# Layer 2's second pass: the spread segment mask in one PSUM buffer, the softmax norm in PSUM

### Which function is being tuned?

```python
msg = jax.nn.softmax(en * r_feat * alpha, axis=-1)     # (E, 2 heads, 32), over the 32 features
g_agg = jax.ops.segment_sum(msg, dst, num_segments=n)
g_sum = jnp.sum(g_agg, axis=1)                         # over the 2 heads
rst = (feat + g_sum) @ W1 + b1
```

### What does the change do?

ScalarE's spread mask gets one buffer in PSUM (banks 0 to 3) in place of two in SBUF. It is written for block b + 1 once the scan of block b is done, ahead of the copy of b's sums; block 0's mask is written before the pass. `l2_cont` gets T zeros at its end, since a mask is now also written for block 32, which no scan reads. The norm and its reciprocal stand in PSUM, two buffers as before.

```diff
-        l2_goes_on = [take(T * F, F, T) for _ in range(2)]
-        l2_norm = [take(2 * T, T, 2) for _ in range(2)]
-        l2_cont = take(C)
+        l2_cont = take(C + T)
...
+        l2_goes_on = half(0, F * T).rearrange("p (f t) -> p f t", t=T)
+        l2_norm = [half(4 + q, 2 * T).rearrange("p (t h) -> p t h", h=2) for q in range(2)]
...
+            def spread_mask(b):
+
+                act.activation(l2_goes_on, bc(l2_cont[:, bass.ds(b * T, T)], [P, F, T], 1), ACT.Copy)\
+                   .then_inc(L2["goes_on_ready"], 1)
+
             def turn_sums(b, r, i):
 
                 q = r % 2
-                act.activation(l2_goes_on[q], bc(l2_cont[:, bass.ds(b * T, T)], [P, F, T], 1), ACT.Copy)\
-                   .then_inc(L2["goes_on_ready"], 1)
                 act.wait_ge(L2["msg_free"], b + 3)
+                spread_mask(b + 1)
                 act.wait_ge(L2["stored"][q], i * (8 * ZRING) + r // 2 * 16)
...
+            act.wait_ge(L2["msg_free"], 2)
+            spread_mask(0)
             z_blocks(act.Fori, 2, exponentials, turn_sums)
...
-            run(v.tensor_copy(l2_cont, cont[:, 0:C]))
+            run(v.tensor_copy(l2_cont[:, 0:C], cont[:, 0:C]))
+            run(v.memset(l2_cont[:, C:], 0.0))
...
-                v.tensor_tensor_scan(flat(l2_scanned[q]), flat(l2_goes_on[q]), flat(l2_msg[q]), 0.0, ALU.mult, ALU.add)\
+                v.tensor_tensor_scan(flat(l2_scanned[q]), flat(l2_goes_on), flat(l2_msg[q]), 0.0, ALU.mult, ALU.add)\
```

### What did one profiled run look like?

The page is one execution under the profiler, slowest core; times in us unless marked ns, Lnnn a source line. Parts: engine busy times, 40 slices in busy tenths (PEclk is TensorE's granted clock), DMA queues, the critical chain, the costliest instruction groups (busy, mean ns, idle before and its releaser), DMA issues. The chain is left out here.

```text
span 10362.5 us, 43185 instructions
## 1 busy us (share of the span) xinstructions
PE 2671.9 (26%) x6744; PEld 1462.6 (14%) x6744; DVE 5367.5 (52%) x10192; ACT 881.3 (9%) x981; POOL 7524.3 (73%) x7615
## 2 busy tenths in 40 slices
PE   3300000000000000010000000000049999999993
PEld 2200000000000000010000000000034444444441
DVE  9705111122111111122666666679928888888894
ACT  0000000000000000000111111104421111111110
POOL 6777777767777777777777777747757777777774
PEclk9999999999999999985555555555555555555555
DMA  1442111112111111112333333323311111111111
GB/s 32 14 15 57 28 28 28 28 28 52 53 53 53 53 53 53 53 39 71 106 106 106 106 106 106 106 79 140 145 33 29 33 40 33 36 36 33 39 33 24
DMA packets 383727, 587.16 MB, mean 57 GB/s; under 512 B 223463, under 2 KB 316643, under 8 KB 361848
## 3 DMA queue, kind: packets, MB, share of 16 engines
q0 software_dynamic: 232160, 148.47, 10.3%
q1 hardware_dynamic: 91624, 353.83, 9.8%
q10 hardware_dynamic: 59824, 83.85, 3.3%
HBM read 348.50 MB, written 237.17 MB: 57 GB/s over the span
## 5 line engine op out<-in xcount | busy, mean ns | idle before, releaser
L544 POOL DMA_INDIRECT arena<-tab,arena x4992 | 4730.1, 948 | 1518.1 <-issue 1512.9
L544 POOL DMA_INDIRECT arena<-tab_src,arena x1664 | 1572.5, 945 | 502.2 <-issue 502.2
L931 PE MATMUL psum<-w_mlp,arena 65*128 65x256 f32 x3328 | 1566.5, 653 | 113.6 <-DVE arena L1415 113.6
L931 PEld LDWEIGHTS psum<-w_mlp,arena 65*128 65x128 f32 x3328 | 1052.7, 331 | 985.4 <-issue 733.0
L1207 DVE TENSOR_TENSOR arena<-arena,psum 128x1664 f32<-128x1664 f32 x32 | 60.4, 1888 | 1794.4 <-DMA arena<-tab,arena 1794.4
L920 PE MATMUL psum<-arena,w_mlp 32*64 32x512 f32 x832 | 813.0, 1082 | 1.0 <-DVE x_sb L1004 1.0
L868 PE MATMUL psum<-arena,from_left 128*128 128x32 f32 x6 | 1.9, 412 | 2831.7 <-DVE arena L978 2236.3
L1237 DVE TENSOR_TENSOR_SCAN arena<-psum,arena 128x52 f32<-128x52 f32 x2048 | 447.3, 300 | 370.1 <-DMA arena<-fill 370.1
L898 PE MATMUL psum<-diag,ones 128*128 128x128 f32 x8 | 2.1, 441 | 2239.3 <-DVE diag L1278 2239.3
L1140 DVE TENSOR_TENSOR arena<-arena 128x52 f32 x32 | 8.1, 252 | 1047.4 <-DMA arena<-tab,arena 1044.5
L1415 DVE TENSOR_TENSOR arena<-psum,arena 128x256 f32<-128x256 f32 x1248 | 535.9, 482 | 0.0
(11 more groups left out here) (232 smaller groups left out, 5307.6 us busy)
## 6 DMA issues: line engine op xcount, KB each, us to landing
arena<-tab,arena POOLq DMA_INDIRECT x4992, 2.4
sums<-arena SPq DMA_DIRECT2D x96, 832.0 KB, 3.9
fill<-arena ACTq DMA_DIRECT2D x32, 1664.0 KB, 5.8
arena<-in_edge_attr SPq DMA_DIRECT2D x32, 1664.0 KB
arena<-fill SPq DMA_DIRECT2D x32, 1664.0 KB, 7.9
message_logits<-arena SPq DMA_DIRECT2D x32, 1664.0 KB, 11.7
arena<-message_logits SPq DMA_DIRECT2D x32, 1664.0 KB, 7.6
sums<-arena ACTq DMA_DIRECT2D x32, 884.0 KB, 3.7
```

Source lines behind the costliest of these rows:

```text
L544: pool.indirect_dma_start(out=to, out_offset=None, in_=table, in_offset=bass.IndirectOffsetOnAxis(ap=idx, axis=0)).then_inc(done, 16)
L931: last = pe.matmul(flat(bank[2 + q])[:, t * WN:(t + 1) * WN], l3_h[q][:, t * P:(t + 1) * P], w_mlp2[:, :], start=True, stop=True)
```

### How long did it take before?

| | |
|---|---|
| time, median of 3 | 10365.5 us (10365.24 to 10368.24) |
| profiled execution | 10364.36 us, span 10362.5 us |
| DVE busy, whole span | 5367.5 us (52%) |
| POOL busy, whole span | 7524.3 us (73%) |
| DVE busy, 7200 to 7400 us | 198.75 of 200 us |
| POOL busy, 7200 to 7400 us | 157.27 of 200 us |
| ACT busy, 7200 to 7400 us | 95.84 of 200 us |

### What was predicted before the run?

The prediction took VectorE to bound layer 2's second pass. Scans were to save 105 us and multiplies 40, together 145 us, less 10 us allowed for the load and carry step, giving 10230 us, range 10216 to 10265.

### Faster or slower?

Faster: a run takes 1.4% less time than it did.

The kernel after takes 10219.48 us, median of 4 runs (10216.7 to 10220.85), against 10366.87 us (10365.24 to 10368.28) for the kernel before beside it: a ratio of 0.9858, 95% interval 0.984 to 0.9875, so 147 us less. The profiled executions differ as much: spans of 10362.5 and 10214.9 us.

What follows compares the result with a forecast made beforehand.

Steps and rivals of the forecast that it cites:

- That the long scans and multiplies were waiting, and not working slowly.: Layer 2's second pass: scans of 7.02 us and multiplies of 4.97 wait for GpSimd's instruction; 3.62 and 3.63 without it.
- That a PSUM operand would end it though GpSimd computes.: Second pass: with one operand from PSUM, scan and multiply should not wait and take 3.62 us each.
- The prediction's row for a multiply from PSUM: First pass: a same-size multiply with a PSUM operand took 3.62 us, all 30 alike, while GpSimd only issued gathers.
- That VectorE sets the pace, and not ScalarE.: Second pass: VectorE bounds it, hardly idling; ScalarE's mask, sum copy and exponential need about 8.3 us a turn and should fit.
- The sum.: Second pass: scans from 221.0 to 116 us, multiplies from 156.2 to 116, removing 105 + 40 = 145 us.
- The forecast turn of 12.05 us: Second pass: each of 32 turns of 16.6 us loses 4.55 us, leaving about 12.05 us.
- The 10 us allowed for the load of the next block and the carry step: Second pass: the load, 7.6 us after the sum copy, may make GpSimd late and meet the SBUF-only carry step; 10 us allowed.
- That the mask would not be late in its one buffer.: Second pass: the one mask buffer costs little, being rewritten right after a scan, some 8 us before the next.

### Why was the prediction right?

The main cause: two of VectorE's instructions read both operands from SBUF while GpSimd worked on SBUF, and the one that came second stood still until the other had ended. With one operand in PSUM they wait no more: the 32 scans went from 221.0 to 116.0 us and the 32 multiplies from 156.2 to 115.9, which is 145.3 us where the whole kernel gained 147 (10366.87 to 10219.48 us). Another 3.6 us of the pass come from the mask being written earlier, so that the last scan waits 1.3 us for it and not 4.9.

- **That the long scans and multiplies were waiting, and not working slowly.** The prediction took it from the scan's 7.02 us beside GpSimd against 3.62 beside an idle GpSimd. Right: with all tiles in SBUF and GpSimd's head sum cut in two halves, the scan took 5.27 us, about half a head sum less, and the second half lasted 5.3 us in place of 1.95. Two engines that shared a bandwidth would have left the scan near 7.0, since GpSimd still had the whole sum to do. Nor did the one that came first lose anything: the head sum took 3.69 us beside the waiting scan and 3.70 beside the one that no longer waits. The Trainium skill, on the page "SBUF — State Buffer", section "Who interferes with whom", says that the two engines contend only over a port pair that they share, which is an exclusive lock, that a VectorE instruction with two SBUF inputs contends with a GpSimd instruction that reads SBUF, and that one with at most one SBUF input, outside the two-port modes, does not. This case agrees, also for the scan: with both operands in SBUF it took 7.02 us beside a head sum of 3.69, with one in PSUM 3.62 beside one of 3.70.
- **That a PSUM operand would end it though GpSimd computes.** The prediction's row for a multiply from PSUM came from a stretch where GpSimd only issued gathers, so this was a step beyond the rows. It held: with the norm alone in PSUM all 32 multiplies took 3.62 us, those beside GpSimd's weighting too, the scans stayed at 6.99, and the kernel took 10329.51 us (ratio 0.9962).
- **That VectorE sets the pace, and not ScalarE.** The chain of waits gave ScalarE 24% of the pass, which suggests that the earlier mask was what helped. With the new order alone, both tiles in SBUF, the kernel took 10367.8 us (ratio 0.9998): no gain that shows in the time. VectorE was busy for 524.45 of the pass's 532.75 us, its waits for GpSimd counted in. Here that says more than a chain that is put together from semaphores, since these waits go through none.
- **The sum.** 145 us less 10 was forecast, 10230 us. The scans and multiplies gave 105.0 and 40.3 us, against forecast terms of 105 and 40. The forecast turn of 12.05 us takes the mean saving, 4.55 us, off a full turn; a full turn lost more (4.73, to 11.87 us), since the last scan and three of the multiplies had waited for nothing.
- **The 10 us allowed for the load of the next block and the carry step: the one term that was mis-sized.** The load did come late, and GpSimd waited 1.85 us for it in a typical turn, but the weighting still ended at about the time that the multiply did. The carry step, with both tensors still in SBUF, was held up in the first turn (1.92 us) and by up to 0.15 us in three others; the median is 0.28. The term was worth about 2 us in all, and without it the forecast would have been 10220. That it came out so small is in part luck: in a typical turn the weighting ended 0.16 us before the multiply (7163.74 and 7163.90 us), in another 0.27 us after it, so a load only a little slower would have lengthened the turns. A still faster VectorE would therefore soon wait for the load; that is an estimate from these turns.
- **That the mask would not be late in its one buffer.** Right: the scans sat idle 1.3 us in all for it. ScalarE needs 1.56 + 3.62 + 2.96 = 8.1 us of the 11.87 us turn (8.3 was forecast).

The two parts, the mask and the norm, don't quite add up: with the mask alone in PSUM the kernel took 10272.83 us (97 us gained by its ratio, 0.9906), with the norm alone about 39 us were gained, 137 in all of 147. The reason shows in the multiply, which with the mask alone in PSUM took longer than before: 167.6 us for all 32 where it took 156.2, so the norm is worth 11.4 us more once the mask is moved. The turns are shorter then, and the weighting begins later against VectorE's reduce (0.02 us after it before, 0.08 to 1.07 us after it then, the later where its load is late), so it ends later in the multiply that waits for it.

### What carries over to other kernels?

When a VectorE instruction with two SBUF operands takes longer beside a GpSimd instruction than it does alone, add the rest of GpSimd's instruction to its own length: if that gives the long time, it is probably waiting, and one operand moved to PSUM, if it fits there, can save the wait. Here the two moves together saved all of it (145 us), and the mask alone 105 us of scans, of which 11 went back into longer multiplies. Cutting GpSimd's instruction smaller only moved the wait to the next instruction with two SBUF operands; take all such instructions of the turn together, the short ones too, before forecasting a gain.

### What was not expected of the hardware?

- Busy time in the profile contains this waiting, on both sides. GpSimd's tick, an addition of one number per partition, took up to 3.54 us before and at most 0.64 after (median of the whole program 0.20 in both; in the pass alone 3.51 before and 0.19 after), and GpSimd's busy time in the pass fell from 389.28 to 294.53 us with the same 119 instructions. With the head sum cut in two, GpSimd was busy for 200.00 of 200 us, and yet the kernel was no slower.
- Which engine goes first alternated where both had instructions waiting. With the head sum cut in two, VectorE's scan came between GpSimd's two halves, its multiply between GpSimd's two weightings, and the carry step after the second.
- In that kernel the turn comes close to the plain sum of the instructions that shut each other out, taken at their lengths without waiting: GpSimd's 3.69 + 0.20 + 5.94 and VectorE's 3.62 + 3.62 + 0.28 us are 17.35, against 16.55 us measured. With the mask alone in PSUM the sum is 13.73, and the turns seen were 13.3 and 13.9. So the sum is an estimate of the turn in these two kernels, and no run shows that it limits it. With the norm alone in PSUM the sum is the same 13.73 and the turn was 15.24: there VectorE's own instructions one after the other (reduce 3.60, reciprocal 0.82, multiply 3.62, carry step 0.28, scan 6.99 with its wait) already make 15.3.
